# Two mask products of a folded key tile, moved within VectorE's order in a sliding-window attention layer on eight Trainium2 cores

**Profile.** The page is one execution under the profiler, slowest core; times in us unless marked ns, Lnnn a source line. Parts: engine busy times, 40 slices in busy tenths (PEclk is TensorE's granted clock), DMA queues, the critical chain, the costliest instruction groups (busy, mean ns, idle before and its releaser), DMA issues.

```text
span 1658.2 us, 24445 instructions; the slowest of 8 cores (1650.9 to 1658.2 us)
## 1 busy us (share of the span) xinstructions
PE 1609.3 (97%) x7500; PEld 732.0 (44%) x7580; DVE 978.6 (59%) x1761; ACT 447.6 (27%) x661; POOL 292.4 (18%) x463
## 2 busy tenths in 40 slices
PE   7999999998899999999999999999999999999997
PEld 2444444443344444444444444444444444444443
DVE  1227777654787777777613331777777777344555
ACT  1026666402433233323211011332332332000022
POOL 6014445530101010010000000001010101011143
PEclk9999999999999999999999999999999999999999
DMA  9978798777997544454558766745445445897122
GB/s 141 158 129 122 120 140 141 154 137 145 188 206 146 101 79 92 84 95 84 97 109 177 163 131 139 141 87 92 88 77 102 77 92 98 166 226 130 25 92 112
DMA packets 146446, 202.41 MB, mean 122 GB/s; under 512 B 93456, under 2 KB 95760, under 8 KB 145296
## 3 DMA queue, kind: packets, MB, share of 16 engines
q0 software_dynamic: 41152, 136.33, 47.7%
q1 hardware_dynamic: 103440, 55.86, 15.1%
q10 hardware_dynamic: 1728, 8.65, 1.5%
HBM read 282.59 MB, written 25.17 MB: 186 GB/s over the span
## 4 chain that ended last, share of the span: by engine, by line
PE 87%; DMA 5%; issue 3%; DVE 2%; POOL 1%; SPq 1%; DVEq 0%; ACT 0%; POOLq 0%; ACTq 0%
PE ps L400 46%; PE ps L470 22%; PE ps L497 5%; PE ps L312 3%; PE ps L359 3%; DMA xo<-x_own 2%; PE ps L295 2%; DMA wo<-wo_bs 2%; DMA pT<-prb 1%; PE ps L376 1%; PE ps L259 1%; PE ps L271 1%; PE ps L283 1%; PE ps L274 1%; PE ps L334 1%
## 5 line engine op out<-in xcount | busy, mean ns | idle before, releaser
L470 PE MATMUL ps<-wd,ht 128*128 128x512 bf16 x1630 | 357.4, 379 | 2.7 <-DVE wd L560 0.9
L470 PEld LDWEIGHTS ps<-wd,ht 128*128 128x128 bf16 x1664 | 162.7, 98 | 197.3 <-issue 1.5
L400 PE MATMUL ps<-yT,cmb 128*128 128x512 f16 x1024 | 227.9, 381 | 4.3 <-DVE yT L695 4.3
L400 PE MATMUL ps<-yA,raw 128*128 128x512 f16 x1024 | 226.2, 379 | 0.0
L400 PE MATMUL ps<-yC,cmb 128*128 128x512 f16 x1024 | 226.2, 379 | 0.0
L1150 POOL DMA_DIRECT2D raw<-wg_is x64 | 34.0, 531 | 697.9 <-PE ps L400 598.4
L400 PEld LDWEIGHTS ps<-yT,cmb 128*128 128x128 f16 x1024 | 100.6, 98 | 126.6 <-issue 7.1
L400 PEld LDWEIGHTS ps<-yC,cmb 128*128 128x128 f16 x1024 | 100.2, 98 | 120.8
L400 PEld LDWEIGHTS ps<-yA,raw 128*128 128x128 f16 x1024 | 100.2, 98 | 120.8
L560 DVE TENSOR_SCALAR wd<-wd 128x2048 bf16<-128x2048 bf16 x52 | 35.5, 692 | 171.4 <-DMA wd<-wd_bs 171.4
L1007 ACT ACTIVATE raw<-raw 128x2048 f16<-128x2048 f16 x64 | 121.8, 1904 | 33.8 <-DMA raw<-wg_is 32.3
(11 more groups left out here) (121 smaller groups left out, 1776.6 us busy)
## 6 DMA issues: line engine op xcount, KB each, us to landing
raw<-wg_is POOLq DMA_DIRECT2D x64, 512.0 KB, 5.5
raw<-wu_is POOLq DMA_DIRECT2D x64, 512.0 KB, 7.5
wd<-wd_bs POOLq DMA_DIRECT2D x52, 512.0 KB, 7.0
wq<-wq_os POOLq DMA_DIRECT2D x16, 512.0 KB, 36.9
wo<-wo_bs POOLq DMA_DIRECT2D x16, 512.0 KB, 7.0
Sx<-x_res POOLq DMA_DIRECT2D x32, 256.0 KB, 6.4
ybk<-y1s SPq DMA_DIRECT2D x32, 256.0 KB, 9.7
y1s<-ybk SPq DMA_DIRECT2D x32, 256.0 KB, 5.0
```

Source lines behind the costliest of these rows:

```text
L400: mm = t.matmul(bank((14 * p + x) % 8), w[:, 128 * k:128 * k + 128], y[:, 512 * k:512 * k + 512], start=(k == 0), stop=(k == 7))
L470: mm = t.matmul(bank(j), hcols((4 * s + c) % HALF, 128 * j, 128), wd[w % 4][:, 512 * c:512 * c + 512], start=(n == 0 and c == 0), stop=(n ...
```

**Starting point.**

- runs (us): 1660.8, 1659.19, 1751.2; median 1660.8
- profiled execution: time, span of its slowest core: 1659.73, 1658.2
- spans of the 8 cores: 1650.9 to 1658.2
- granted TensorE clock, by core: 0.994 to 0.997
- TensorE / VectorE / ScalarE / GpSimd busy, whole span: 97% / 59% / 27% / 18%
- TensorE in the chain that ended last: 87%

**Computes.**

```python
q = (x @ Wq)   # 16 heads of 128;  k, v = x @ Wk, x @ Wv: 4 heads, each shared by 4 query heads
band = (ki >= qi + 1) & (ki <= qi + W)          # W = 512: each query sees 512 keys
scores = where(valid, q @ k.T / 128, -inf)
attn = softmax(scores) @ v
x = layernorm(x + attn @ Wo)
x = layernorm(x + ffn(x))        # int weights, gate and up 2048 -> 8192, silu, down 8192 -> 2048
```

**Change tried.**

`far_keys` goes behind the minimum and the reciprocal of the same step (n = 11+4m). `own_keys` goes behind the minimum and the reciprocal of the next step (n = 12+4m). No operation is added, removed or resized, and TensorE's order is as before.

```diff
                     v.copy_predicated(sc[:, 384:512], ltr[:, :], far).then_inc(ve_fold, 1)
-                if n >= PLAG and n % 4 == PLAG % 4 and n - PLAG < NIT:
-                    far_keys((n - PLAG) // 4)
                 if n < NIT:
                     v.wait_ge(ve_fold, n + 1)
                     v.tensor_reduce(mins[n % 8][:, :], sc, AX.X, ALU.min).then_inc(ve_min, 1)
-                if n >= PLAG and n % 4 == PLAG % 4 and n - PLAG < NIT:
-                    own_keys((n - PLAG) // 4)
                 if 2 <= n < NIT + 2:
                     m = n - 2
                     v.wait_ge(ac_exp, m + 1)
                     v.reciprocal(rec[m % 8][:, :], sums[m % 8][:, :]).then_inc(ve_rec, 1)
+                if n >= PLAG and n % 4 == PLAG % 4 and n - PLAG < NIT:
+                    far_keys((n - PLAG) // 4)
+                if n > PLAG and n % 4 == (PLAG + 1) % 4 and n - PLAG - 1 < NIT:
+                    own_keys((n - PLAG - 1) // 4)
```

**After the run.** Change in run time: +0.81%.

| | before | after |
|---|---|---|
| median of 7 runs (us) | 1660.02 | 1673.22 |
| ratio, 95% interval | 1 | 1.0081 [1.0069, 1.0093] |
| profiled execution, span of its slowest core | 1658.2 | 1671.0 |
| VectorE busy | 978.6 | 971.3 |
| first to last value product (L295), median of the 8 cores | 205.0 | 218.6 |

The kernel is slower by 0.8%, some 13 us, as forecast in direction and a little less than forecast in size (1679). A group is four steps. In half of the groups TensorE adds a mask to the scores by further matmuls; the usual group is one without them. The two last rows are read from the starts of the value products (L295) in the traces.

What follows compares the result with a forecast made beforehand. TensorE was taken to bound attention (busy 39.03 of 40 us); 32 groups losing 0.5 to 0.65 us each, 16 to 21 us, with later stages only shifting, gave 1679 us, range 1666 to 1691.

Steps and rivals of the forecast that it cites:

- The main cause: Attention, step 12+4m: the second mask product, behind minimum and reciprocal, holds TensorE's value products, which start 0.55 us later.
- The wait of the far scores: Far scores (L340) wait for the previous step's fold once in four steps, 8.0 us in all; this nearly goes.
- Nothing is won back later: Steps after the value products: VectorE's work hides behind them, so the loss is neither handed on nor won back.
- The size: Loss in attention: 0.5 to 0.65 us in each of 32 groups, 16 to 21 us in all.
- the sum of the prediction: From the fold at 247.43 through minimum, reciprocal and second product: value products at about 249.04, not 248.49, 0.55 us later.
- The start of the fold of step 12+4m: With the second product no longer ahead of it, this fold starts about 0.33 us earlier, at 247.43.
- The release of the value products: From the end of the second mask product to TensorE's start: 0.14 us, as between fold and far scores.
- The group that was read: The four steps in the timeline before the change, with value products at 248.49, from which the times were taken.
- The way to the other side: VectorE catches up, value products are not held: 1648 to 1653 us; no chance of its own given.
- the wait row: Trace total of TensorE's waits at the far scores (L340) for the previous step's fold: 8.0 us.

**Why the prediction was right, and what was mis-sized.**

Once in four steps (a group) VectorE makes two mask products; TensorE's value products read them. The fold is VectorE's copy that merges the far scores into the tile, once a step.

**The main cause: right.** The prediction said that the second mask product, laid behind the minimum and the reciprocal of step 12+4m, would hold the value products, which are next in TensorE's order, and that this would exceed what the earlier fold gives back. In the changed kernel TensorE waits 26.1 us for that product, in 30 of 32 groups, and usual groups lie 6.74 us apart in place of 6.35. Two runs show the cause from both sides. With VectorE's new order kept and only the value products moved a step later the kernel took 1651.6 us, some 22 us less. With the second product taken out from behind the minimum and the reciprocal, and put straight behind the fold, it took 1659.5 us.

**The wait of the far scores would nearly go: right.** It was 8.0 us in 19 times and is not among TensorE's waits any more.

**Nothing is won back later: right.** The stage from the first to the last value product is 13.6 us longer (205.0 to 218.6 us), and the kernel 13.2 us (1660.0 to 1673.2). VectorE's slack, 1.7 us ahead of the fold two steps on, cannot be used, since it waits there for TensorE's scores.

**The size: somewhat too large.** The forecast was 0.5 to 0.65 us in each of 32 groups, 16 to 21 us; it is 13.6 / 32 = 0.42 us in the mean and 0.39 us in the usual group, where the sum of the prediction has 0.55. Three terms were off.
- The start of the fold of step 12+4m was put 0.36 us too late. The prediction moved it by the second product's place alone (0.33 us) and kept the first product at its old duration. But that product took 0.72 us (median) because it ran beside GpSimd's scaling; in its new place it starts 0.25 us ahead of the scaling (247.47 and 247.72) and takes 0.41 us. Counted from the fold of the step before, the fold came at 247.80 - 246.40 = 1.40 us, where the prediction's sum has 247.43 - 245.67 = 1.76. With the first product alone put back to its old place it took 0.76 us (median) again.
- The release of the value products was put 0.11 us too short: they start 0.25 us behind the end of the product (249.28 and 249.53), and the prediction took 0.14 us from another pair of instructions.
- The group that was read has its value products 2.82 us behind the fold of step 11+4m; the usual group has them at 2.73. That made the loss 0.09 us too small.

Together 0.55 - 0.36 + 0.11 + 0.09 = 0.39 us. The second and third error hid part of the first, so the total came nearer than the fold's term did.

**So the change is a loss and a gain.** Moving the second product alone made the kernel 1.0118 of before, with a stage of 225.1 us. The first product's move takes back 6.5 us of that stage, 0.34 us in a usual group (7.08 to 6.74).

**The way to the other side did not come about, but its size was right.** The prediction put the time without a hold of the value products at 1648 to 1653 us, by the wait row of 8.0 us or up to 0.4 us in each of 32 groups. For that VectorE would have had to catch up, and it did not. When the hold was taken away in another way, with the value products a step later, the kernel took 1651.6 us; the usual group was 0.41 us shorter than in the kernel before (6.35 to 5.94) and the stage 9.8 us (205.0 to 195.2). That is more than the 8.0 us that the wait row names, and the timelines show one reason. The profile counts idle time from the end of the matmul ahead, whose record lasts 0.38 us. In the kernel before, the far scores started 0.77 us behind the scores (247.40 and 248.17), of which 0.39 us are booked as a wait; in the changed kernel, where nothing holds them, they start 0.21 us behind (248.13 and 248.34). The delay was thus 0.56 us and not 0.39. With the value products a step later the far scores ahead of them start 0.36 us behind (249.25 and 249.61): 0.77 - 0.36 = 0.41 us, what the usual group gained.

**What to carry to other kernels.**

When work is moved within one engine's order, look for its reader on the bottleneck engine and count what now stands between: an order that frees the engine earlier at one place can still lose, if the reader comes too soon behind the work that was moved. Here one step more of distance turned a loss of 0.8% into a gain of 0.65%. Take an instruction's duration from a place like the one that it gets, not from the one that it leaves: who runs beside it changes with the place. And cost a wait on TensorE from start to start against a group that does not wait, not by the idle time alone.

**What the runs showed of the hardware.**

A VectorE product of two bf16 operands that starts while GpSimd scales a tile does not, in nearly all such cases of these traces, end until 0.27 us after GpSimd. The sums, from the timelines (end of the scaling, end of the product): in the kernel before 245.87 + 0.69 = 246.56 and 246.05 + 0.78 = 246.83; with both products in step 11+4m 247.49 and 247.76; with the second product behind the fold 246.35 and 246.62. Alone it takes 0.41 us. The Trainium skill, in "SBUF — State Buffer", section "SBUF: two separate sides", states that a VectorE instruction with two SBUF inputs and a GpSimd instruction that reads SBUF share a port pair by an exclusive lock, so that the later one waits for the whole of the earlier. The trace agrees for VectorE as the later one, in that its end follows GpSimd's end by a fixed time; that this is 0.27 and not 0.41 us suggests that 0.14 us of the instruction are not held.

The other way round the traces show it too. In the kernel before, a product and a scaling that starts 0.32 us before the product's end (208.16):

```profile
207.73 0.43 DVE L613 TENSOR_TENSOR pT<-pT,prt 128x512 bf16<-128x512 bf16 x1
207.84 0.88 POOL L1123 TENSOR_SCALAR prb<-prb,rec 128x512 bf16<-128x512 bf16 x1 [1.49 <-DVE rec L637]
```

The scaling takes 0.88 us, where it takes 0.69 by itself, and ends 0.56 us after the product. In the usual group of the kernel after it starts only 0.16 us before the product's end (247.72 and 247.88), ends 0.55 us after it, and loses just 0.02 us. So where the first product now stands it delays GpSimd hardly at all.

A release is not one figure: the far scores started 0.14 us behind the end of the fold that they waited for, the value products 0.25 us behind the end of the mask product.
